# Attention with the value accumulators in one bank, three score banks, and one value product per position

## What was changed

The two accumulators of the query halves become one bank: a group of 32 rows holds nine rows of each half (eight values and the sum), which the value weights reach by a window into a padded tile. The freed bank is a third score bank, taken in rotation. A position has one order, SSSVSMMSSMMSSMMMM, with both halves' value product in one burst of 16 matmul instructions. The copy at a group's end is one rather than two, the transposes are four rather than eight, and VectorE's division is two instructions rather than one. The second value tile lies over the rotary tables and is set later.

```diff
+VROWS = DH + 1
+VPAD = 42
...
+def set_v_group(pool, m, slot, done):
+    pool.memset(m.vgroup[slot], 0.0).then_inc(done, 1)
+    pool.wait_ge(done, 1)
+    pool.memset(m.vgroup[slot][:, :, :, VROWS + DH:VROWS + DH + 1], 1.0).then_inc(done, 1)
+    pool.wait_ge(done, 2)
...
-            pe.wait_ge(av_kept, 2 * (4 * bb + uu) + 3)
-            for qt in range(LT):
-                last = pe.transpose(out[:, qt * P:(qt + 1) * P],
-                                    m.avs[:, qt // 4, (qt % 4) * P:(qt % 4 + 1) * P], m.ident[:, :])
+            pe.wait_ge(av_kept, 4 * bb + uu + 2)
+            for t in range(4):
+                last = pe.transpose(out[:, t * P:(t + 1) * P], m.avs[:, t * P:(t + 1) * P], m.ident[:, :])
...
-            t = src[:, :].rearrange("p (q h r) -> p q h r", h=GH, r=32)
+            t = src[:, 0:HALF].rearrange("p (q h r) -> p q h r", h=GH, r=32)[:, :, :, 0:NC * VROWS]
+            t = t.rearrange("p q h (c r) -> p c q h r", c=NC)
             dve.wait_ge(turn_free, n)
-            dve.reciprocal(m.recip[:, :, :], t[:, :, :, DH]).then_inc(recip_done, 1)
+            dve.reciprocal(m.recip[:, :, :].rearrange("p (c q) h -> p c q h", c=NC), t[:, :, :, :, DH]).then_inc(recip_done, 1)
             dve.wait_ge(recip_done, g + 1)
             o = m.attn[:, bb, :, uu * GH * DH:(uu + 1) * GH * DH].rearrange("p q (h d) -> p q h d", d=DH)
-            dve.tensor_tensor(o, t[:, :, :, 0:DH], m.recip[:, :, :].unsqueeze(3).to_broadcast([P, LT, GH, DH]),
-                              ALU.mult).then_inc(turn_free, 1)
-    def score_bank(b, u, s, c, h):
-        n = CH * (s - WIDE_FROM) + GH * c + h
-        if not (isinstance(b, int) and (b, u) == (B - 1, NG - 1)) or n < 0:
-            return m.st[h % 2][:, :], 2
-        banks = [m.st[0][:, :], m.st[1][:, :]] + [m.mx[0][:, j * HALF:(j + 1) * HALF] for j in range(2)]
-        return banks[n % 4], (2 if n < 2 else None if n < 4 else 4)
+            for c in range(NC):
+                qs = slice(4 * c, 4 * c + 4)
+                last = dve.tensor_tensor(o[:, qs, :, :], t[:, c, :, :, 0:DH],
+                                         m.recip[:, qs, :].unsqueeze(3).to_broadcast([P, 4, GH, DH]), ALU.mult)
+            last.then_inc(turn_free, 1)
...
+    UNITS = NG * LT * CH
+    WIDE = CH * (LT * (NG - 1) + WIDE_FROM)
+    banks = m.st + [m.mx[0][:, j * HALF:(j + 1) * HALF] for j in range(2)]
+    usual = [i % 3 for i in range(UNITS - 1)] + [1]
+    final = usual[:WIDE] + [(3, 4, 0, 1, 2)[i % 5] for i in range(UNITS - WIDE)]
+    def before(order, i):
+        for d in range(1, UNITS):
+            if (order[i - d] if i >= d else usual[i - d]) == order[i]:
+                return d
+    def score_place(b, u, s, c, h):
+        i = CH * (LT * u + s) + GH * c + h
+        order = final if isinstance(b, int) and b == B - 1 else usual
+        fresh = order is final and WIDE <= i < WIDE + 2
+        return i, banks[order[i]], None if fresh else before(order, i)
     def scores(pe, b, u, s, c, h):
-        k = CH * (LT * (4 * b + u) + s) + GH * c + h
-        bank, before = score_bank(b, u, s, c, h)
-        if before is None:
+        i, bank, since = score_place(b, u, s, c, h)
+        k = UNITS * b + i
+        if since is None:
             pe.wait_ge(turn_free, first_turn(B - 1, NG - 1))
-        elif not isinstance(k, int) or k >= 2:
-            pe.wait_ge(exp_done, k - before + 1)
+        elif not isinstance(k, int) or k >= 3:
+            pe.wait_ge(exp_done, k - since + 1)
...
-    def product(pe, b, u, s, c):
+    def product(pe, b, u, s):
         g = 4 * b + u
-        if s == 0 and c == 0:
+        if s == 0:
             pe.wait_ge(v_ready, g + 1)
-            pe.wait_ge(av_kept, 2 * g + 1)
-        pe.wait_ge(exp_done, CH * (LT * g + s) + GH * (c + 1))
-        for h in range(GH):
-            last = pe.matmul(m.av[c][32 * h:32 * h + 32, :], m.vgroup[:, u % 2, s, h, :],
-                             m.probs[:, s % 2, h, c * HALF:(c + 1) * HALF], start=(s == 0), stop=(s == LT - 1))
+            pe.wait_ge(av_kept, g + 1)
+        pe.wait_ge(exp_done, CH * (LT * g + s + 1))
+        for c in range(NC):
+            at = VROWS * (1 - c)
+            for h in range(GH):
+                last = pe.matmul(m.av[0][32 * h:32 * h + 32, :], m.vgroup[u % 2][:, s, h, at:at + 32],
+                                 m.probs[:, s % 2, h, c * HALF:(c + 1) * HALF], start=(s == 0 and c == 0),
+                                 stop=(s == LT - 1 and c == NC - 1))
         last.then_inc(pv_done, 1)
+    ORDER = "SSSVSMMSSMMSSMMMM"
     def position_pe(pe, b, u, pos, turns, n, slot, has_next):
         makers = [turn_pe(pe, b, u, n + k, t, (slot + k) % 2) for k, t in enumerate(own_turns(turns))]
-        for c in range(NC):
-            for part, chunk in ROUTES.get((pos, c), []) if not has_next else []:
+        unit = 0
+        for at, what in enumerate(ORDER):
+            for part, chunk in ROUTES.get((pos, at), []) if not has_next else []:
                 if part == "turn":
                     rt.turn(pe, chunk, route_bank)
                 elif part == "project":
                     rt.project(pe, chunk)
                 else:
                     rt.sum_choices(pe, 0)
-            for what in ("S0", "S1", "V", "S2", "M", "S3", "M", "M", "M"):
-                if what == "V":
-                    if pos > 0 and (pos <= LT or has_next):
-                        product(pe, *step_of(b, u, pos - 1), c)
-                elif what[0] == "S":
-                    if pos < LT or has_next:
-                        scores(pe, *step_of(b, u, pos), c, int(what[1]))
-                elif makers:
-                    if next(makers[0], "end") == "end":
-                        makers.pop(0)
+            if what == "V":
+                if pos > 0 and (pos <= LT or has_next):
+                    product(pe, *step_of(b, u, pos - 1))
+            elif what == "S":
+                if pos < LT or has_next:
+                    scores(pe, *step_of(b, u, pos), unit // GH, unit % GH)
+                unit += 1
+            elif makers:
+                if next(makers[0], "end") == "end":
+                    makers.pop(0)
...
-            for c in range(NC):
-                if pos < LT or has_next:
-                    exps(act, *step_of(b, u, pos), c, range(2))
-                if pos == LT:
-                    act.wait_ge(pv_done, 2 * (LT * (4 * b + u) + LT - 1) + c + 2)
-                    act.activation(m.avs[:, c, :], m.av[c][:, :], ACT.Copy).then_inc(av_kept, 1)
-                if pos < LT or has_next:
-                    exps(act, *step_of(b, u, pos), c, range(2, GH))
+            if pos < LT or has_next:
+                exps(act, *step_of(b, u, pos), range(3))
+            if pos == LT:
+                act.wait_ge(pv_done, LT * (4 * b + u + 1) + 1)
+                act.activation(m.avs[:, :], m.av[0][:, :], ACT.Copy).then_inc(av_kept, 1)
+            if pos < LT or has_next:
+                exps(act, *step_of(b, u, pos), range(3, CH))
...
+            set_v_group(pool, m, 1, v_set)
...
-        m.avs = scratch[:, L:2 * L].rearrange("p (c t) -> p c t", c=NC)
+        m.avs = scratch[:, L:L + HALF]
...
-        m.vgroup = m.sb("v_group", [P, 2, LT, GH, 32])
+        first_v = m.sb("v_group", [P, LT * GH * VPAD])
+        m.vgroup = [a.rearrange("p (t h r) -> p t h r", t=LT, h=GH) for a in (first_v[:, :], rope[:, 0:LT * GH * VPAD])]
...
-        m.st = [m.ps(f"scores{i}", [P, HALF]) for i in range(2)]
+        m.st = [m.ps(f"scores{i}", [P, HALF]) for i in range(3)]
         m.mx = [m.ps(f"turn{i}", [P, L]) for i in range(2)]
-        m.av = [m.ps(f"av{i}", [P, HALF]) for i in range(2)]
+        m.av = [m.ps("av", [P, HALF]), m.st[2]]
```

More of the change, by code:

```diff
@@ L467, in _ @@
             if attention:
[L469 to L474, removed]
+                set_v_group(pool, m, 0, v_set)
             for h in range(gathered_halves):
@@ L977, in attention_stage @@
     v_ready = m.sem("v_group_ready")
+    v_set = m.sem("second_v_group_set")
     turn_full = m.sem("turn_full")
@@ L998, in attention_stage @@
     SHIFT_LOADED = 16 * 3
-    ROUTES = {(4, 1): [("turn", 0)], (5, 0): [("turn", 1), ("project", 0)], (5, 1): [("turn", 2), ("project", 1)],
-              (6, 0): [("turn", 3), ("project", 2)], (6, 1): [("turn", 4), ("project", 3)],
-              (7, 0): [("turn", 5), ("project", 4)], (7, 1): [("project", 5)], (8, 0): [("sum", None)]}
+    ROUTES = {(4, 8): [("turn", 0)], (5, 0): [("turn", 1), ("project", 0)], (5, 8): [("turn", 2), ("project", 1)],
+              (6, 0): [("turn", 3), ("project", 2)], (6, 8): [("turn", 4), ("project", 3)],
+              (7, 0): [("turn", 5), ("project", 4)], (7, 8): [("project", 5)], (8, 0): [("sum", None)]}
     route_bank = [m.mx[1][:, 0:HALF]]
@@ L1129, in scores @@
         if s == 0 and c == 0 and h == 0:
             pe.wait_ge(shift_loaded[u], SHIFT_LOADED * (b + 1))
```

(33 more changed lines are left out.)

## What the kernel has to compute

```python
def attn(x, w_qkv, w_out):                  # x: layernormed, (4, 1024, 128)
    q, k, v = split(x @ w_qkv.T)            # 16 heads of 8
    q, k = rope(q), rope(k)
    scores = einsum('blhd,bmhd->bhlm', q, k) * 8 ** -0.5
    attn = softmax(scores, axis=-1)
    out = einsum('bhlm,bmhd->blhd', attn, v).reshape(B, L, D)
    return out @ w_out.T

x = x + 0.5 * ffn(layernorm(x))
x = x + attn(layernorm(x), w_qkv, w_out)
x = x + 0.5 * ffn(layernorm(x))
```

## Baseline

| what | value |
|---|---|
| runs | 1169.85, 1171.4, 1176.79 us (median 1171.4) |
| span of the profiled execution | 1168.5 us |
| TensorE matmul busy | 1012.0 us, 87% |
| VectorE busy | 860.5 us, 74% |
| ScalarE busy | 725.3 us, 62% |
| GpSimd busy | 210.4 us, 18% |
| TensorE granted clock, 300 to 1000 us | 0.99 to 1.00 |

### One profiled run, no edit

One profiled execution on the slowest core, in us unless ns is written; L12 is line 12 of the kernel. 1 busy time (PEld: TensorE's weight loads), 2 busy tenths in 40 slices (PEclk: granted clock), 3 DMA queues, 4 the chain that ended last, 5 costly groups with the idle time before them and its releaser, 6 DMA issues. The chain is left out here.

```text
span 1168.5 us, 18816 instructions
## 1 busy us (share of the span) xinstructions
PE 1012.0 (87%) x5766; PEld 426.9 (37%) x5766; DVE 860.5 (74%) x1292; ACT 725.3 (62%) x1523; POOL 210.4 (18%) x274
## 2 busy tenths in 40 slices
PE   2469568789999999999999899999999999983990
PEld 2469535012323232232332223233233233443990
DVE  5747679997788877678878688878878886644772
ACT  1158546106777776677777677777777776752870
POOL 2472467200000000000000000000000000117255
PEclk9999878558999999999999999999999999995995
DMA  9835317810101102011010101202111000026454
GB/s 290 205 121 143 89 56 219 273 36 8 43 2 43 38 7 45 1 43 28 16 43 1 44 10 34 43 1 43 27 17 43 1 2 3 1 65 172 142 144 120
DMA packets 96792, 77.80 MB, mean 67 GB/s; under 512 B 14505, under 2 KB 79045, under 8 KB 96709
## 3 DMA queue, kind: packets, MB, share of 16 engines
q1 hardware_dynamic: 92613, 68.32, 21.9%
q0 software_dynamic: 4096, 8.40, 2.5%
HBM read 43.96 MB, written 31.06 MB: 64 GB/s over the span
## 5 line engine op out<-in xcount | busy, mean ns | idle before, releaser
L1088 DVE TENSOR_REDUCE maxima<-turn 128x1 f32<-128x1024 f32 x512 | 602.7, 1219 | 142.8 <-PE turn L1051 142.8
L1202 ACT ACTIVATE shared<-scores 128x512 f32<-128x512 f32 x1000 | 544.9, 595 | 241.9 <-PE scores L1131 241.3
L1131 PE MATMUL scores<-q_stacks,k_stacks 99*128 99x512 bf16 x1000 | 358.0, 389 | 12.1 <-issue 6.2
L1051 PE MATMUL turn<-k_stacks,q_stacks 96*128 96x512 bf16 x1024 | 326.0, 402 | 17.5 <-DMA k_stacks<-k_parts 6.8
L1143 PE MATMUL av<-shared,v_group 128*32 128x512 f32 x2048 | 274.4, 608 | 0.0
L1131 PEld LDWEIGHTS scores<-q_stacks,k_stacks 99*128 99x128 bf16 x1000 | 96.7, 98 | 366.3 <-ACT shared L1202 299.9
L1051 PEld LDWEIGHTS turn<-k_stacks,q_stacks 96*128 96x128 bf16 x1024 | 97.0, 99 | 143.4 <-DVE maxima L1088 40.1
L1306 POOL TENSOR_TENSOR maxima_negated<-zeros,maxima 128x32 f32<-128x32 f32 x16 | 4.0, 253 | 557.1 <-DVE maxima L1088 557.1
L374 POOL DMA_INDIRECT attn_tokens<-slots_out,slot_indices x64 | 64.7, 1011 | 73.0 <-DMA slots_out<-scratch 49.9
L257 POOL DMA_INDIRECT slots_in<-attn_tokens,slot_indices x64 | 64.6, 1010 | 64.5 <-DVE slot_indices L328 45.7
L590 PE MATMUL av<-shared 128*128 128x128 f32 x480 | 73.0, 275 | 0.1
(11 more groups left out here) (142 smaller groups left out, 686.9 us busy)
## 6 DMA issues: line engine op xcount, KB each, us to landing
q_stacks<-q_parts SPq DMA_DIRECT2D x16, 576.0 KB
k_stacks<-k_parts SPq DMA_DIRECT2D x48, 192.0 KB
scratch<-slots_in SPq DMA_DIRECT2D x20, 384.0 KB, 3.7
slots_out<-scratch SPq DMA_DIRECT2D x20, 384.0 KB, 2.5
q_parts<-shared SPq DMA_DIRECT2D x18, 256.0 KB, 4.2
q_parts<-attn_tokens SPq DMA_DIRECT2D x18, 256.0 KB, 4.9
slots_in<-zeros SPq DMA_DIRECT2D x2, 1920.0 KB, 13.2
shared<-in_L_ffn_w_dram SPq DMA_DIRECT2D x2, 1792.0 KB, 11.2
```

The costliest lines, as they stand in the source:

```text
L1051: last = pe.matmul(out[:, c * HALF:(c + 1) * HALF], m.qs[0:SHIFT, uu, h, qt * P:(qt + 1) * P], m.ks[0:SHIFT, uu, h, c * HALF:(c + 1) * HAL ...
L1088: dve.tensor_reduce(m.maxima[:, uu % 2, j:j + 1], src[:, :], AX.X, ALU.max).then_inc(turn_free, 1)
L1131: pe.matmul(bank, m.ks[0:KROWS, u, h, s * P:(s + 1) * P], m.qs[0:KROWS, u, h, c * HALF:(c + 1) * HALF], start=True, stop=True).then_inc(sc ...
L1202: act.activation(m.probs[:, s % 2, h, c * HALF:(c + 1) * HALF], score_bank(b, u, s, c, h)[0], ACT.Exp, scale=SCALE).then_inc(exp_done, 1)
```

## Timing with the edit

Run time went up by 4.2%.

The kernel after takes 1222.41 us (median of four runs, 1222.0 to 1227.17) against 1170.97 us before (a fourth run lies beside the three above): ratio 1.0419, 95% interval 1.0375 to 1.0463, slower by 51 us. The profiled execution took 1222.78 us, with a span of 1221.0 us, at the same mean granted clock as before (0.934 against 0.933).

A forecast was written before the change was run, and what follows sets the result against it. A TensorE-VectorE loop was to bound each position at about 6.25 us, 50.0 per group; with the extra turn 51.0 against 49.0, so 14 groups at +2.0 give +28 us: 1200 us, range 1168 to 1225.

The forecast's parts named there:

- The loop: Per position, TensorE's fourth turn waits for VectorE's second reduction, holding scores and burst behind it: 6.2 us, about 6.25 with handovers.
- The burst: 16 value matmuls in one stretch on TensorE, put at 1.8 to 2.0 us, say 1.9; eight took 1.00 us.
- The base per group: Attention's group of eight positions before the change: 49.0 us, from 523 exponentials in 400 us; 51.0 forecast after.
- The extra turn at the group's end: Turn for the outputs, finished by VectorE in 0.36 + 0.42 us before, now one more instruction: about 1.0 us per group.
- The last two groups: Attention's last two groups, after the 14 with full turns at +2.0 us each, were to change little.
- The other side: Fourth turn's buffer free in time: TensorE's own work bounds, 5.4 us per position, 44.5 per group, about 1110 us; faster 0.18.

## Review

### Why the prediction was right, and which term was too small

The main cause of the slowdown is a loop between TensorE and VectorE that the single value burst opens up: TensorE cannot fill the fourth turn of a position until VectorE has reduced the second, and behind that fourth turn it holds, in order, three scores, a burst of 1.85 us and one more score before it fills another turn. A position took 6.31 us in it, against 5.76 us before. With the value product put back into two bursts, and the packed bank and the third score bank kept, the kernel took 1146.0 us, 2.3% less than before the change; so the single burst, with the order it is set in, costs more than the whole 51 us lost.

The forecast was 1200 us, in a range of 1168 to 1225; measured were 1222.4 us, near the top. The direction and the mechanism came as forecast; of the size, 28 us were forecast and 51 measured.

- **The loop.** It was summed from the rows before as first turn, two reductions, fourth turn, three scores, burst and score, 6.25 us with handovers. Measured: 6.31 us, with each part within 0.1 us of its forecast. Halving each reduction (1217 ns to 688 ns on average) cut the position to 5.51 us and the kernel to 1123.7 us; moving one score out of the loop cut it to 6.10 us and the kernel to 1201.6 us. Both leave the burst as it was, and the halved reductions were run once.
- **The burst.** It was taken as 1.9 us and measured 1.85 us, less than the two bursts it replaces (2.00 us). The change did save TensorE time; TensorE spent it, and more, waiting.
- **The base per group: the step that failed.** A group is the eight positions of four heads. The forecast set 51.0 us per group against 49.0 before, +2.0 us in 14 groups. The 49.0 was an average over 400 us, and it holds a longer stretch wherever the loop over batches turns, which the 51.0 did not hold. GpSimd's copy of the values, once per group, shows both. Before:

```profile
509.24 0.40 POOL L1293 COPY v_group<-shared 128x256 f32 x1 [12.61 <-PE av L1143]
557.15 0.40 POOL L1293 COPY v_group<-shared 128x256 f32 x1 [12.61 <-PE av L1143]
...
652.99 0.40 POOL L1293 COPY v_group<-shared 128x256 f32 x1 [12.63 <-PE av L1143]
705.74 0.40 POOL L1293 COPY v_group<-shared 128x256 f32 x1 [12.61 <-PE av L1143]
```

  The same copy after (rope_tables is the second value tile, which lies over those tables):

```profile
524.89 0.43 POOL L1315 COPY v_group<-shared 128x256 f32 x1 [12.02 <-PE av L1163]
576.50 0.42 POOL L1315 COPY rope_tables<-shared 128x256 f32 x1 [12.03 <-PE av L1163]
...
679.87 0.43 POOL L1315 COPY rope_tables<-shared 128x256 f32 x1 [12.04 <-PE av L1163]
736.72 0.43 POOL L1315 COPY v_group<-shared 128x256 f32 x1 [12.02 <-PE av L1163]
```

  Inside a batch a group is 47.9 us before (509.24 to 557.15) and 51.6 us after (524.89 to 576.50): +3.7 us, not +2.0. Across the turn of a batch it is 52.8 us (652.99 to 705.74) and 56.9 us (679.87 to 736.72). Over the 13 groups from the third copy to the last the sum is 632.2 us before (312.86 to 945.06) and 684.2 us after (310.48 to 994.67): +52.0 us, the whole loss. The forecast of 51.0 for a group after was thus close to 51.6; the base it was set against was 1.1 us too high, and the smaller misses were the loop (8 × 0.06 = 0.5 us) and the extra turn at the group's end.
- **Three groups with a low clock.** Of the 52.0 us, about 48 are 13 times the 3.7 us; most of the rest lies in three groups in which TensorE's granted clock was low for a few us. The two groups in which the batch turns grew by 1.2 and 0.4 us more than a plain one: at the first, TensorE stood idle for 3.58 us, and from 481.9 to 486.5 us, with three scores and nearly all of a burst, the granted clock was 0.50, the lower of its two levels, 1.2 GHz of 2.4. Before, the same place had an idle of 3.14 us and a clock of 0.50 from 468.3 to 471.0 us, with two scores and most of a burst of eight. And one group inside a batch took 53.6 us (413.74 to 467.33): behind two waits of 0.48 and 0.84 us the clock was 0.59 from 424.9 to 429.1 us, and the burst there was recorded with 3.07 us instead of 1.92.
- **The extra turn at the group's end.** This turn, in which TensorE transposes the finished outputs and VectorE divides them, was put at 1.0 us. That position ran from one burst at 632.29 to the next at 639.82, 7.53 us, which is 1.22 us over a plain one; a group earlier it was 1.10 us over (580.68 to 588.09).
- **The last two groups.** They were forecast to change little. From the last of these copies to the end, a stretch that holds them and the experts behind attention, the kernel after takes 226.3 us against 223.4, 2.9 us more. That is small beside the 52.0 us of the 13 groups, which all lie ahead of it, but not nothing; it hardly shows in the 52.5 us between the two spans because the kernel after is 2.4 us ahead at the third copy (310.48 against 312.86).
- **The other side.** Had the fourth turn's buffer been free in time, TensorE's own work was to give 5.4 us per position and about 1110 us. The kernel with half reductions, where it nearly is, took 5.51 and 1123.7 us.

What the rest of the change was worth shows in the kernel with two bursts: a group inside a batch takes 46.5 us there (546.81 to 593.27 between two value copies) against 47.9 before. A plain half position takes 2.84 us against 2.88, with the second score of a pair no longer waiting for its bank (the two in 0.60 us against 0.64); over 16 halves that is about 0.7 us. The other half of the 1.4 us lies at the group's end. Before, each of the two halves in which ScalarE copied an accumulator out took 3.08 us, and the half with the transposes 4.26; with two bursts in the packed bank the one copy lengthens no half, and the half with the transposes takes 3.87. Whether the packing, the third score bank or the copy's later place brought this was not tried apart.

The Trainium skill's page "Perfetto Trace Analysis", under "Optimization Strategy", says that the same gap, repeating on the engine that should be saturated, can mean too little SBUF or PSUM for the next tile. This case's trace agrees: TensorE's weight loads wait 1.02 us in front of the fourth turn of a plain position, for one of two PSUM buffers. The kernel before had the same two buffers and no such wait, so here it was the order of the work that made them too few.

### What to carry to other kernels

Before work on an in-order engine is gathered into one burst, add up the loop that it closes with the engine it feeds: the time without new work has to be covered by what the buffers hold. Here VectorE had 1.8 us of work left when the fourth turn's matmuls were through (606.29 to the end of its reductions at 608.05), and the next turn reached it only at 609.75. The single burst was cheaper in itself, 1.85 us against 2.00 for two; split around the feeding matmuls again, it kept the gain of the rest of the change and lost the wait. And take the base of a per-group sum from neighbouring instances of one event, not from an average that holds other stretches.

### What the runs showed of the hardware

The 16 value matmuls overlap: each is recorded with about 0.61 us, and 16 together hold TensorE for 1.85 us, eight for 1.00 us, so doubling a burst adds 0.85 us. A reduction's time follows its length, with a fixed part: 1217 ns on average for 1024 elements and 688 ns for 512, 529 ns for the 512 elements between them, which leaves an estimated 160 ns for the fixed part. The Trainium skill's page "VectorE: DVE Perf Modes", in its section on the perf-mode tier table, lists this reduction at the lowest rate for every kind of operand; the trace agrees, at about one element per nanosecond and partition. TensorE's granted clock fell to its lower level (0.50, 1.2 GHz of 2.4) behind idle times of 3.14 and 3.58 us at the turn of a batch, and a burst of 16 that lay almost wholly in such a stretch was recorded with 3.51 us instead of 1.92.
